# Grams of a chunk made ahead of the experts' fourth part of the chunk two in front, an earlier leaf load, and q's products in place in PSUM

## The edit

The Gram of a chunk, which was made at the start of the chunk before it, is made at the end of the chunk two in front, ahead of the experts' fourth part, and the cross products follow behind that part; their copies on ScalarE move likewise. SyncE loads the leaf matrix ahead of the scatters for the level of 8. VectorE writes the products for q over their inputs in PSUM and adds them from there to `zq` in SBUF; the temporaries `tmpq` and `tmps` go. TensorE waits for the additions (`q_step`, `c_used`) where it waited for the products.

```diff
--- before.py
+++ after.py
@@ -516,12 +516,10 @@
         z = two("z", HT)
         zq = [t[:] for t in two("zq", HT)] + [xn[:, i * HID:(i + 2) * HID] for i in (11, 13)]
         tmp = sb("tmp", HT)
-        tmpq = sb("tmpq", HT)
         uc = sb("uc", HT)
         u8 = [uc[:, 0:H * 8], uc[:, H * 8:H * 16]]
         u16 = uc[:, H * 16:H * 32]
         us = sb("us", HT)
-        tmps = xn[:, 9 * HID:11 * HID]
         wk = two("wk", HT)
         uts = sb("uts", 6 * P)
         ut = uts[:, 0:2 * P]
@@ -584,7 +582,7 @@
         st_scaled = counted("st_scaled", 4)
         c_used = counted("c_used", 3)
         s_ready = counted("s_ready", 4)
-        cs_used = counted("cs_used", 2)
+        q_made = counted("q_made", 2)
         o_ready = counted("o_ready", 1)
         dve_step = counted("dve_step", DVE_STEPS)
         q_step = counted("q_step", 3)
@@ -737,15 +735,15 @@
                     sp.dma_start(flat(leaf_dram, COL[LEAF - 2], (1, NM), (1, 1)),
                                  flat(gram_dram, (LEAF - 2) * (ROW + 1) + 1, (LEAF * (ROW + 1), NM), (1, 1))
                                  ).then_inc(leaf_spread.sem, 16)
-                for o in range(2):
-                    for x in range(2):
-                        diagonal(g8_dram, (2 * o + x) * P, o * 16 * (ROW + 1), 8, x, 4 * P, HROW, H, gram_spread)
                 for x in range(2):
                     diagonal(g16_dram, x * 2 * GP, 0, 16, x, 2 * P, HROW, H, gram_spread)
                 sp.wait_ge(leaf_spread.sem, leaf_spread.at(r, 16 * LEAF_PARTS))
                 if m is not None:
-                    sp.wait_ge(u_ready.sem, u_ready.at(m, 0))
+                    sp.wait_ge(u_ready.sem, u_ready.at(m + 1, 0))
                 sp.dma_start(leafm[c][:], flat(leaf_dram, 0, (0, P), (1, LM))).then_inc(leaf_in[c], 32)
+                for o in range(2):
+                    for x in range(2):
+                        diagonal(g8_dram, (2 * o + x) * P, o * 16 * (ROW + 1), 8, x, 4 * P, HROW, H, gram_spread)
                 for i, k in ((2, 4), (1, 2)):
                     diagonal(gq_dram, i * 2 * GP, 0, k, 1, 2 * P, 2 * k * (ROW + 1), H * CH // (2 * k), gq_spread)
                 with nc.allow_non_contiguous_dma(reason="single elements of a diagonal"):
@@ -756,16 +754,16 @@
                                  flat(gram_dram, CH, (ROW + 1, HT), (1, 1))).then_inc(gq_spread.sem, 16)
                 sp.wait_ge(gram_spread.sem, gram_spread.at(r, 16 * GRAM_PARTS))
                 if m is not None:
-                    sp.wait_ge(c_mm.sem, c_mm.at(m, 0))
+                    sp.wait_ge(c_mm.sem, c_mm.at(m + 1, 0))
                 sp.dma_start(gram[c][:, 0:4 * P], flat(g8_dram, 0, (4 * P, P), (1, 4 * P))).then_inc(gram_in[c], 16)
                 sp.dma_start(gram[c][:, 4 * P:8 * P].rearrange("p (q n) -> p q n", q=4),
                              flat(g16_dram, 0, (2 * P, P), (GP, 4), (1, P))).then_inc(gram_in[c], 16)
                 sp.wait_ge(gq_spread.sem, gq_spread.at(r, 16 * GQ_PARTS))
                 if m is not None:
-                    sp.wait_ge(wk_ready.sem, wk_ready.at(m, 0))
+                    sp.wait_ge(wk_ready.sem, wk_ready.at(m + 1, 0))
                 sp.dma_start(kqd[c][:], flat(kqd_dram, 0, (0, P), (1, HT))).then_inc(kqd_in[c], 32)
                 if m is not None:
-                    sp.wait_ge(cs_mm.sem, cs_mm.at(m, 2))
+                    sp.wait_ge(cs_mm.sem, cs_mm.at(m + 1, 2))
                 sp.dma_start(grams[c][:].rearrange("p (q n) -> p q n", q=6),
                              flat(gq_dram, 0, (2 * P, P), (GP, 6), (1, P))).then_inc(gq_in[c], 32)
 
@@ -777,18 +775,19 @@
                 sp.dma_start(flat(t, 0, (n, P), (1, n)), kn[:, 0:n]).then_inc(zeroed, 16)
             sp.wait_ge(zeroed, 48)
             grams_of(0, 0)
+            grams_of(1, 1, turns=1)
 
             def pair(p):
                 for b in range(NTB):
                     n = p * NTB + b
                     for c in range(2):
-                        grams_of(n * 2 + c + 1, 1 - c, n * 2 + c, n + 1)
+                        grams_of(n * 2 + c + 2, c, n * 2 + c, n + 1 + c)
 
             pair(0)
             with sp.Fori(0, PAIRS - 1) as q:
                 pair(q + 1)
             for c in range(2):
-                turns = NCH // 2 + 1 - c
+                turns = NCH // 2 + 1
                 sp.wait_ge(leaf_in[c], 32 * turns)
                 sp.wait_ge(gram_in[c], 32 * turns)
                 sp.wait_ge(gq_in[c], 32 * turns)
@@ -1114,7 +1113,7 @@
 
             def fours_turn(r):
 
-                pe.wait_ge(cs_used.sem, cs_used.at(r, 1))
+                pe.wait_ge(q_step.sem, q_step.at(r, 2))
                 for g in range(2):
                     mm = pe.transpose(bank_p[:, g * P:(g + 1) * P], us[:, (2 + g) * P:(3 + g) * P], ident)
                 mm.then_inc(uts_mm.sem, 1)
@@ -1148,11 +1147,6 @@
                     m = n * 2 + c
                     r, rc = m + 1, 1 - c
 
-                    pe.wait_ge(in_done[rc], (n + c) * 16 + 16)
-                    pe.wait_ge(x_cp.sem, x_cp.at(m, 0))
-                    pe.wait_ge(cs_used.sem, cs_used.at(m, 0))
-                    gram_heads(r, rc)
-                    cross_heads(m, c)
                     pe.wait_ge(z_ready.sem, z_ready.at(m, 2))
                     state_sum(m, 0)
                     state_sum(m, 1)
@@ -1192,11 +1186,20 @@
                     level_turn(m, 4, uc, 4)
                     pe.wait_ge(ut_cp.sem, ut_cp.at(m, 4))
                     z_cross()
+                    pe.wait_ge(in_done[c], n * 16 + 32)
+                    pe.wait_ge(q_step.sem, q_step.at(m, 3))
+                    gram_heads(m + 2, c)
                     experts(q, b, c, 3)
+                    pe.wait_ge(gs_cp.sem, gs_cp.at(m + 2, 1))
+                    cross_heads(m + 1, rc)
 
             pe.wait_ge(zeros, 2)
             z_state(0, 0)
             z_cross()
+            pe.wait_ge(in_done[1], 16)
+            gram_heads(1, 1)
+            pe.wait_ge(gs_cp.sem, gs_cp.at(1, 1))
+            cross_heads(0, 0)
 
             for b in range(NTB):
                 for c in range(2):
@@ -1207,7 +1210,9 @@
                     for c in range(2):
                         chunk(q + 1, q, b, c)
             block_down(PAIRS - 1, -1, 2)
-            pe.wait_ge(cs_used.sem, cs_used.at(NCH, 0))
+            pe.wait_ge(q_step.sem, q_step.at(NCH, 0))
+            pe.wait_ge(gs_cp.sem, gs_cp.at(NCH + 1, 1))
+            pe.wait_ge(x_cp.sem, x_cp.at(NCH, 4))
             small_turn(NCH, 1, kn_cp.at(NCH, 0))
             pe.wait_ge(gq_in[1], NCH // 2 * 32)
             small_sum(NCH, 1, 0)
@@ -1233,6 +1238,14 @@
                 act.wait_ge(gram_mm.sem, gram_mm.at(r, 1))
                 act.wait_ge(gram_out.sem, gram_out.at(r, 0))
                 copy(gs[:], bank_p[:, 0:4 * ROW]).then_inc(gs_cp.sem, 1)
+
+            def cross_copy(m):
+
+                act.wait_ge(x_mm.sem, x_mm.at(m, 1))
+                for a in range(4):
+                    rows = slice(a * CH, (a + 1) * CH)
+                    copy(cross4[rows, :, a], bank_p[rows, 256:512].rearrange("p (g n) -> p g n", g=4)
+                         ).then_inc(x_cp.sem, 1)
 
             def block_load(i, row):
 
@@ -1338,12 +1351,6 @@
             def chunk(p, q, b, c):
                 n = p * NTB + b
                 m = n * 2 + c
-                act.wait_ge(x_mm.sem, x_mm.at(m, 1))
-                gram_copy(m + 1)
-                for a in range(4):
-                    rows = slice(a * CH, (a + 1) * CH)
-                    copy(cross4[rows, :, a], bank_p[rows, 256:512].rearrange("p (g n) -> p g n", g=4)
-                         ).then_inc(x_cp.sem, 1)
                 act.wait_ge(o_ready.sem, o_ready.at(m, 0))
                 store(m)
                 copy(a_cur[c][:], inb[c][:, 3 * HT:4 * HT]).then_inc(a_cp.sem, 1)
@@ -1376,8 +1383,12 @@
                 turned_fours(m)
                 z_copy(m, c)
                 turned(m, 4, 4 * P)
+                gram_copy(m + 2)
                 experts(q, b, c, 3)
-
+                cross_copy(m + 1)
+
+            gram_copy(1)
+            cross_copy(0)
             for b in range(NTB):
                 for c in range(2):
                     chunk(0, None, b, c)
@@ -1407,7 +1418,7 @@
 
         @block.vector
         def _(dve):
-            for s in (z_ready, u_ready, c_used, s_ready, cs_used, dve_step, q_step, z_step,
+            for s in (z_ready, u_ready, c_used, s_ready, q_made, dve_step, q_step, z_step,
                       h_done):
                 dve.sem_inc(s.sem, s.per)
             def mul(o, x, y):
@@ -1430,20 +1441,22 @@
 
             def smalls(zq, pre2, r):
 
+                ones, twos = bank_p[:, 0:256], bank_p[:, 256:512]
                 dve.wait_ge(cs_mm.sem, cs_mm.at(r, 1))
-                add(halves(zq, 1, 1), halves(zq, 1, 1), blocks(bank_p[:, 0:256], 1)).then_inc(q_step.sem, 1)
```

(31 more changed lines are left out.)

## The computation

```python
def step(St, inp):
    kt, qt, vt, at, bt = inp
    Sk = jnp.einsum('bhij,bhj->bhi', St, kt)
    err = Sk - vt
    Sn = at[..., None] * St - (bt[..., None] * err)[..., None] * kt[:, :, None, :]
    ot = jnp.einsum('bhij,bhj->bhi', Sn, qt)
    return (Sn, ot)
...
x = x + attn(xn, ...) + ffn(xn, ...)      # xn = layernorm(x)
...
logits = xf @ gate_inp.T                  # in ffn: the 4 best of 16 experts for each token
topv, topi = jax.lax.top_k(logits, K)
...
h = jax.nn.silu(g) * u
y = jnp.einsum('neh,ech,ne->nc', h, W_down, dense_w)
```

## Where the time went without the edit

| | before |
|---|---|
| median of 3 runs | 3338.22 us (3336.31 to 3351.89) |
| the profiled execution | 3337.72 us, span 3335.9 us |
| PE (TensorE matmuls) busy | 2685.3 us, 80% |
| DVE (VectorE) busy | 2363.7 us, 71% |
| ACT (ScalarE) busy | 1595.5 us, 48% |
| POOL (GpSimd) busy | 2176.3 us, 65% |
| granted TensorE clock, mean | 0.918 |
| DMA | 578.28 MB, mean 173 GB/s |

### Its profile

The page is one execution under the profiler, slowest core; times in us unless marked ns, Lnnn a source line. Parts: engine busy times, 40 slices in busy tenths (PEclk is TensorE's granted clock), DMA queues, the critical chain, the costliest instruction groups (busy, mean ns, idle before and its releaser), DMA issues. The chain is left out here.

```text
span 3335.9 us, 65555 instructions
## 1 busy us (share of the span) xinstructions
PE 2685.3 (80%) x17728; PEld 2123.2 (64%) x17728; DVE 2363.7 (71%) x7232; ACT 1595.5 (48%) x3734; POOL 2176.3 (65%) x2987
## 2 busy tenths in 40 slices
PE   6999999556667877877888788787777777875899
PEld 3888888444446665666677567666666666664565
DVE  2888888677767777777777677776777777664455
ACT  2666666434334444534444354444445444442665
POOL 0555555479987777767767677776778677675122
PEclk7999999877879999989988898999999899898999
DMA  8534435456666776666667767667677766766653
GB/s 328 189 126 159 155 130 182 171 115 137 140 163 173 180 195 166 176 183 168 177 167 175 189 179 188 168 178 157 171 198 184 183 172 161 171 158 149 242 198 131
DMA packets 545239, 578.28 MB, mean 173 GB/s; under 512 B 253440, under 2 KB 461568, under 8 KB 524288
## 3 DMA queue, kind: packets, MB, share of 16 engines
q1 hardware_dynamic: 472944, 307.07, 37.7%
q0 software_dynamic: 18528, 140.79, 13.5%
q10 hardware_dynamic: 53424, 126.51, 11.8%
HBM read 421.63 MB, written 156.84 MB: 173 GB/s over the span
## 5 line engine op out<-in xcount | busy, mean ns | idle before, releaser
L1417 DVE TENSOR_TENSOR bank<-bank,tmp 128x112 f32<-128x112 f32 (+8 forms) x1984 | 482.7, 243 | 69.3 <-DVE tmp L1414 0.4
L414 DVE SCALAR_TENSOR_TENSOR st<-bank,cw,st 128x256 f32<-128x256 f32 x1152 | 463.1, 476 | 95.5 <-ACT st L380 95.5
L1414 DVE TENSOR_TENSOR tmp<-leafm,bank 128x112 f32<-128x112 f32 (+6 forms) x1792 | 398.3, 222 | 125.6 <-issue 31.5
L870 POOL TENSOR_TENSOR leafm<-leafm,decay 128x1792 f32<-128x1792 f32 x65 | 259.8, 3997 | 289.3 <-DMA leafm<-leaf_dram 288.7
L435 POOL TENSOR_TENSOR st<-st,sg 128x768 f32<-128x768 f32 x129 | 233.5, 1810 | 240.3 <-ACT sg L369 231.2
L345 PE MATMUL bank<-xn,w 128*128 x1536 | 359.3, 383 | 20.0 <-DVEq L400 20.0
L1000 PEld LDWEIGHTS bank<-xn,wblk 128*112 128x112 f32 x2688 | 334.7, 187 | 22.9 <-issue 13.8
L1055 PE MATMUL bank<-gram,uts 128*128 128x256 f32 x512 | 175.4, 448 | 206.7 <-ACT uts L1223 186.5
L1289 ACT ACTIVATE state<-state,tot 128x128 f32<-128x128 f32 x1024 | 313.1, 390 | 54.5 <-DVE state L1417 54.5
L1000 PE MATMUL bank<-xn,wblk 128*112 128x128 f32 x2688 | 338.8, 282 | 0.0
L345 PEld LDWEIGHTS bank<-xn,w 128*128 128x128 f32 x1536 | 291.9, 190 | 65.5 <-issue 20.1
(11 more groups left out here) (181 smaller groups left out, 5889.2 us busy)
## 6 DMA issues: line engine op xcount, KB each, us to landing
spill<-st SPq DMA_DIRECT2D x136, 640.0 KB, 7.1
inb<-spill ACTq DMA_DIRECT2D x66, 1024.0 KB, 5.5
leafm<-leaf_dram SPq DMA_DIRECT2D x65, 896.0 KB
gram<-g_dram SPq DMA_DIRECT2D x130, 256.0 KB
grams<-gq_dram SPq DMA_DIRECT2D x65, 384.0 KB
nb<-betas ACTq DMA_DIRECT2D x66, 256.0 KB, 5.8
ospill<-ob ACTq DMA_DIRECT2D x66, 256.0 KB, 2.9
kqd<-kqd_dram SPq DMA_DIRECT2D x65, 256.0 KB
```

The source lines that it names most:

```text
L414: ins = dve.scalar_tensor_tensor(out=acc, in0=taps_ps[h % 2][i][:, tap:tap + BLK].rearrange("p (c t) -> p c t", c=CPP), scalar=cw[:, w0:w0 ...
L870: pool.tensor_tensor(leafm[c][:], leafm[c][:], decay[:], ALU.mult).then_inc(leaf_ready.sem, 1)
L1414: return dve.tensor_tensor(o, x, y, ALU.mult)
L1417: return dve.tensor_tensor(o, x, y, ALU.add)
```

## Forecast, written ahead of the run

The scan was taken as bound by the loop where VectorE's solve and TensorE's products wait for each other. 3,338 - 45 (q) - 20 (leaf load) + 5 (Gram) = 3,278 us, 3,220 to 3,325 in 8 of 10 cases.

## Measured

The kernel now needs 1.8% more time.

The changed kernel takes 3381.13 us as the median of ten runs (3366.44 to 3394.83), against 3337.01 us for the kernel before in ten runs beside it (3294.80 to 3388.01): a ratio of 1.0179, 95% interval 1.0134 to 1.0224. It is slower, where faster was forecast. The profiled execution took 3353.48 us, less than any of the ten timed ones, so this pair of traces shows about a third of the difference, and little of it in the scan: from the second to the last of GpSimd's 65 products of the leaf matrix it is 2325.1 us before and 2330.0 us after. The kernel before has its median at 3337 us here and at 3406 us beside each of the three sets of experiments (3406.27, 3406.63 and 3406.26 us, on three chips). So the experiments are compared by ratios to the kernel before run beside them, or among kernels that ran beside each other.

The account below looks back on a forecast made before the run.

Parts of the forecast that it names:

- the leaf matrix is loaded and multiplied earlier: In the scan, the earlier leaf load was to remove 20 us of VectorE's 26.7 us wait for the leaf matrix.
- q in place in PSUM: In the scan, VectorE's additions fall to 0.42 us, about 68 us less; two thirds, 45 us, counted as gained time.
- The Gram ahead of the experts' fourth silu: In the scan, Gram matmuls (0.65 us a chunk) and copy delay VectorE's silu wait; mostly absorbed, 5 us lost.
- the strongest way to slower: In the scan, 0.65 us before the fourth silu adds in 64 chunks (42 us), VectorE's gain becomes waits: 3,375 us; slower 0.07.

## Afterwards

### Why the prediction was wrong

**The main cause of the slowdown is the leaf load ahead of the level of 8's scatters.** The change took 3381.13 us against 3337.01 us before, where 3,278 us was forecast. With the load put back behind these scatters, and all else of the change kept, the kernel took 3368.98 us against 3485.75 us for the change beside it, 117 us less, and was 1.1% faster than the kernel before (0.9886 of its time). Given to a kernel without the Gram's new place, the same move took it from 0.9971 to 1.0278 of before.

**The step that failed: "the leaf matrix is loaded and multiplied earlier", counted as a gain of 20 us of the 26.7 us that VectorE waited for it.** The load does not wait for its turn in SyncE's order but for the leaf scatters to land: it went out 12.6 us after the first of them when early in the order and 12.2 us when late, on average over the rounds from 900 to 3000 us. The four scatters ahead of it had been issued while SyncE waited for that landing anyway. Moved behind, they left the round that SyncE makes once a chunk longer: 38.2 us in place of 36.0 us, without the wait for the next Gram. GpSimd waited 456 us for the leaf matrices in place of 304 us (of 2,100), and VectorE 78 in place of 30 us. Filling SyncE's wait with other scatters, those of the small levels, gave 3318.20 us, 0.9750 of before, although the level of 8's scatters stayed behind the load. So the large transfer ahead of these scatters is not by itself what cost.

That the longer round sets the pace of the kernel is the likeliest reading, and is argued in part. For it speaks that this filled wait gave the time back, and that the four kernels at 1.0199 to 1.0279 of before have rounds of 36.9 to 38.2 us and the three at 0.9750 to 0.9971 rounds of 34.9 to 36.0 us. Against it speaks that in one of the slow ones (the change with q's products in SBUF, 1.0258) SyncE still had 107.3 us of slack at the head of its rounds, nearly the 115.2 us of the kernel with q in PSUM alone, which lost nothing; and that the change's first profiled execution (3353.48 us) had a round of 35.4 us. By which wait of the compute engines the loss goes was not found: VectorE's and ScalarE's waits for GpSimd grew by 48 and 109 us with the Gram in its new place, and fell by 16 and 25 us with it in its old place, at the same loss.

The Trainium skill, "DMA: Bandwidth & Descriptors", section "Anatomy of one DMA — SWDGE (gpsimd) path", says of DMAs issued by GpSimd that most of their fixed cost is the confirmation that the data has landed in the target memory, heaviest for HBM. The scatters here are issued by SyncE, so it need not hold for them. The traces show only that SyncE's large waits are for landings of scatters in DRAM (317 us for the leaf scatters in 54 chunks), not what such a wait is made of.

**The prediction had read GpSimd's wait for the leaf matrix and not SyncE's.** The queue's own waits in the trace of before show that the load stood waiting for the leaf scatters to land in 53 of 57 chunks (134.8 us), so that an earlier place in the order could hardly bring it forward. They also show 301.7 us of slack at the head of the rounds, 5.3 us a chunk, which would have made the move look harmless; beside a kernel before of 3406 us, the kernel with q in PSUM alone had 2.1 us a chunk.

**q in place in PSUM: the mechanism was right, its worth was mis-sized.** Writing the products for q over their inputs in PSUM was to shorten VectorE's additions beside GpSimd's work. They fell from 1,125 and 763 ns on average to 420 ns, and VectorE's busy time by 81 us, more than the 68 us counted. The Trainium skill, "SBUF — State Buffer", section "Who interferes with whom", says that a VectorE instruction with two SBUF inputs contends with a GpSimd instruction that reads SBUF, and one with at most one SBUF input, outside the modes that use both ports, does not; the traces agree, with 4.33 us before and 0.42 us after beside the same GpSimd product. But of the 45 us counted as gain in time, the kernel with only this part changed showed 0.29% (interval -0.17% to 0.76%), some 10 us of 3406. VectorE got its time back as longer waits: for TensorE's level products 108 us in that run, and 114 us in the changed kernel against 68 us before. A possible source, not tested, is in the change itself: TensorE may now overwrite the bank only after the addition for q, not after the product.

**The Gram ahead of the experts' fourth silu: counted as 5 us lost, and as the strongest way to slower with 42 us.** (The 3,375 us given for that way do not add up: 3,338 + 42 is 3,380 us. That the change measured 3381.13 us is chance.) It was not the way. With the Gram behind the experts' fourth part the kernel stayed at 1.0199 of before (1.0117 to 1.0282), beside 1.0258 and 1.0279 for two kernels with it in front. With the late leaf load, the Gram's new place and q in PSUM together gave 0.9886, against 0.9971 for q in PSUM alone: a gain of near 1% that is not certain, as the intervals (0.9846 to 0.9927 and 0.9924 to 1.0017) overlap and the two ran on different chips. With the early leaf load the new place gained nothing: 3485.75 us with it and 3483.28 us without, beside each other.

**The sum.** It was 3,338 us less 45 for q and 20 for the leaf load, plus 5 for the Gram. Without the leaf load's 20 us it would have been 3,298 us, 1.2% faster; the kernel without that move measured 1.1% faster. That is partly luck: q's term was too large (some 10 us measured for 45), and the Gram's 5 us lost show in neither pair.

**The clock.** In the experiments the kernels with the early leaf load had a lower granted TensorE clock over their runs: 0.896 to 0.902 on average for the four with the load as the change has it, 0.913 to 0.917 for the three others, 0.909 to 0.911 for the kernel before. How much of the 117 us goes through the clock and how much through the waits alone was not separated. The two profiled executions of the change with the late and with the early load had nearly the same clock, 0.905 and 0.904, and spans of 3375.2 and 3477.5 us: between these two, the clock is not what differs. With the Gram in its old place the same pair had 0.916 and 0.901, and spans of 3386.4 and 3473.9 us: there it differs too.

### What to carry to other kernels

An issuing engine that scatters, waits and loads in order is a pipeline stage of its own. Read its waits as those of the compute engines: how much slack it has at the head of its round, and which issues are hidden in a wait for a landing. Moving four issues out of such a wait did not bring forward the load that waited for the landing (12.6 us against 12.2 us), and the round became longer by 2.2 us. With something else to fill the wait, the load ahead of the same four scatters went with the fastest kernel of all. And the slack of one trace is not a margin to count on: it was 5.3 us a chunk in the kernel before at 3337 us, and 2.1 us in a kernel that took 0.9971 of the time of the one before, at 3389 us on another chip.

### What was not expected of the hardware

A move of four DMA issues of about 0.6 us each (2.46 us for the four in the timeline) in an engine that computes nothing cost 117 us, 1.8 us in each of 64 chunks, not far from their issue time. In the experiments the DMA engines were less busy in the slow kernels, not more: 0.61 to 0.62 of the time from 900 to 3000 us with the early load, 0.70 with the late one. And the order in which SyncE waits 486.8 us for the level of 8's and 16's scatters, with the DMA engines at 0.63, was the fastest of all, 3318.20 us.
